# A hybrid attention, feed-forward and scan layer: fp32 feed-forward products written as fp32r terms

### What is the reference?

```python
x = x + attn_a(layernorm(x), ...)           # spin attention, tanh
x = x + ffn(layernorm(x), w_gate, w_up, w_down)
x = x + attn_b(layernorm(x), ...)           # state-space scan, 16 states
x = x + ffn(layernorm(x), w_gate, w_up, w_down)

def ffn(x, w_gate, w_up, w_down):           # D = 256, FF = 704
    h = silu(fp4_linear(x, w_gate)) * fp4_linear(x, w_up)
    return fp4_linear(h, w_down)
def fp4_linear(x, w):                       # blocks of 16 along the last dim
    return einsum('bsk,nk->bsn', fp4_quant_dequant(x), fp4_quant_dequant(w))
def fp4_quant_dequant(x):                   # scale = max|x| / 6 per block, then
    return GRID[searchsorted(MID, abs(x / scale))] * sign(x) * scale
```

### Which lines change?

The feed-forward weights, the transposed x and the transposed h are each stored as two fp32r tensors: a high half, which ScalarE writes as the copy out of PSUM, and a low half, which VectorE writes as the PSUM value less the high half. Each product becomes three: high by high, high by low, low by high. For the last chunk of down, which has 64 rows of data, rows 64 to 127 hold the same values again; the low half of the weights is written into rows 64 to 127 of the high tensor, so that two products do the work of three. The product of h with its inverse scale moves from VectorE to GpSimd, and the scales of the last tile are computed in two parts. GpSimd also writes the doubled 64 columns. In the scan stage |z| and relu(z) are summed on VectorE before the mean product instead of being two accumulated pairs of products, and the output product runs over 128 rows instead of 16. Buffers of x, h, their codes and transposes go from two to three. Attention's projection starts by pairs of tiles, half of its normalisation moves to VectorE, there are fewer dummy products at the start, and all five call lists are reordered.

```diff
-    WARM_UP = 4
+    WARM_UP = 3
+    DEPTH = 3
-        wguT, wdT = sb("wguT", [P, C, GU]), sb("wdT", [P, FC, D])
+        wgu_hi, wgu_lo = sb("wgu_hi", [P, C, GU], F32R), sb("wgu_lo", [P, C, GU], F32R)
+        wd_hi, wd_lo = sb("wd_hi", [P, FC, D], F32R), sb("wd_lo", [P, FC, D], F32R)
...
+            def twice(quantised, code, scale):
+                b0, b1 = FULL * P // BLK, FF // BLK
+                return nc.gpsimd.tensor_tensor(blocks(quantised[:, FF:FC * P]), blocks(code[:, FULL * P:FF].bitcast(BF16)),
+                                               per_block(scale[:, b0:b1], b1 - b0), ALU.mult)
...
+            def f_y(i):
+                n, part = divmod(i, 2)
+                s, at = n % DEPTH, PARTS[part]
+                b0, b1 = at.start // BLK, at.stop // BLK
+                pool.wait_ge(f_inv_done, scale_count(n, part))
+                nc.gpsimd.tensor_tensor(blocks(h[:, s, at]), blocks(h[:, s, at]), per_block(hinv[:, s, b0:b1], b1 - b0),
+                                        ALU.mult).then_inc(f_y_done, 1)
...
+            def w_lo(i):
+                whole, high, low = w_at(i)
+                dve.wait_ge(w_copied, i + 1)
+                if i >= 2 * N_GU and i % 2:
+
+                    n = FULL - HT_GROUPS[1][0]
+                    nc.vector.scalar_tensor_tensor(low[:, 0:n], whole[:, 0:n], UP_Q, high[:, 0:n].bitcast(F32), ALU.mult,
+                                                   ALU.subtract)
+                    low, whole, high = high[REST:P, n], whole[REST:P, n], high[REST:P, n]
+                nc.vector.scalar_tensor_tensor(low, whole, UP_Q, high.bitcast(F32), ALU.mult, ALU.subtract).then_inc(w_lo_done, 1)
+
+            def x_lo(n):
+                dve.wait_ge(x_T_done, n + 1)
+                nc.vector.scalar_tensor_tensor(xT_lo[:, n % DEPTH], S[0][:, 0:D].rearrange("p (c n) -> p c n", c=C), UP_Q,
+                                               xT_hi[:, n % DEPTH].bitcast(F32), ALU.mult, ALU.subtract).then_inc(x_lo_done, 1)
+
+            def f_lo(i):
+                n, j = divmod(i, 2)
+                c0, c1 = HT_GROUPS[j]
+                dve.wait_ge(f_hT_done, i + 1)
+                nc.vector.scalar_tensor_tensor(hT_lo[:, n % DEPTH, c0:c1], H[j][:, 0:(c1 - c0) * P].rearrange("p (c n) -> p c n", n=P), UP_Q,
+                                               hT_hi[:, n % DEPTH, c0:c1].bitcast(F32), ALU.mult, ALU.subtract).then_inc(f_lo_done, 1)
...
+            def s_sp(t):
+                dve.wait_ge(s_log_done, t + 1)
+                dve.wait_ge(s_z_read, C * t + C)
+                nc.vector.tensor_tensor(zabs[:, t % 2], zabs[:, t % 2], zrelu[:, t % 2], ALU.add).then_inc(s_sp_done, 1)
...
                 to = slice(j * BANK, min((j + 1) * BANK, GU))
-                for c in range(C):
-                    last = nc.tensor.matmul(gu_ps[:, to], xT[:, n % 2, c], wguT[:, c, to], start=(c == 0), stop=(c == C - 1))
+                terms = ((xT_hi, wgu_hi), (xT_hi, wgu_lo), (xT_lo, wgu_hi))
+                for k, (left, right) in enumerate(terms):
+                    for c in range(C):
+                        last = nc.tensor.matmul(gu_ps[:, to], left[:, n % DEPTH, c], right[:, c, to], start=(k == 0 and c == 0),
+                                                stop=(k == 2 and c == C - 1))
                 last.then_inc(f_gu_ready, 1)
...
                 for c in range(*HT_GROUPS[j]):
-                    rows = P if c < FULL else REST
-                    last = nc.tensor.matmul(DN[:, 0:D], hT[0:rows, n % 2, c], wdT[0:rows, c], start=(c == 0), stop=(c == FC - 1))
+                    terms = ((hT_hi, wd_hi), (hT_hi, wd_lo), (hT_lo, wd_hi)) if c < FULL else ((hT_hi, wd_hi), (hT_lo, wd_hi))
+                    for k, (left, right) in enumerate(terms):
+                        last = nc.tensor.matmul(DN[:, 0:D], left[:, n % DEPTH, c], right[:, c], start=(c == 0 and k == 0),
+                                                stop=(c == FULL and k == 1))
```

More of the change, by code:

```diff
@@ L211, in w_size, with w_at, scale_part, scale_count @@
             return GU_PIECES[k][1] * D if k < N_GU else FF
+        def w_at(i):
+            k, j = divmod(i, 2)
+            if k < N_GU:
+                t0, nt = GU_PIECES[k]
+                at = slice(t0 * P, (t0 + nt) * P)
+                return G[j][:, 0:nt * P], wgu_hi[:, j, at], wgu_lo[:, j, at]
+            r, c0, c1 = (k - N_GU) * P, *HT_GROUPS[j]
+            return S[1][:, 0:(c1 - c0) * P].rearrange("p (c n) -> p c n", n=P), wd_hi[:, c0:c1, r:r + P], wd_lo[:, c0:c1, r:r + P]
+        LAST = 2 * T - 1
+        def scale_part(k):
+            n, whole, first = min(k, LAST), slice(0, HB), PARTS[0].stop // BLK
+            if k < LAST:
+                return n, whole, 3 * n + 3
+            return (n, slice(0, first), 3 * n + 2) if k == LAST else (n, slice(first, HB), 3 * n + 3)
+        def scale_count(n, part):
+            return n + 1 + (part if n == LAST else 0)
         block = ctx.enter_context(nc.Block())
@@ L303, in f_q @@
                 n, part = divmod(i, 2)
-                s, at = n % 2, PARTS[part]
+                s, at = n % DEPTH, PARTS[part]
                 b0, b1 = at.start // BLK, at.stop // BLK
                 pool.wait_ge(f_shift_done, i + 1)
[L307 to L311, removed]
+                pool.wait_ge(f_s1_done, scale_count(n, part))
+                if n >= DEPTH:
+                    pool.wait_ge(f_hT_ready, i - 2 * DEPTH + 1)
+                last = nc.gpsimd.tensor_tensor(blocks(hq[:, s, at]), blocks(hk[:, s, at].bitcast(BF16)),
+                                               per_block(hs1[:, s, b0:b1], b1 - b0), ALU.mult)
+                if part == 1:
+                    last = twice(hq[:, s], hk[:, s], hs1[:, s])
+                last.then_inc(f_q_done, 1)
             def s_skip(t):
@@ L330, in _ @@
             nc.gpsimd.memset(mhalf_c[:], -0.5).then_inc(const_set, 1)
-            nc.gpsimd.memset(hq[:, :, FF:FC * P], 0.0).then_inc(pad_set, 1)
-            for k in range(N_GU, N_W):
-                nc.gpsimd.memset(wst[k][:, FF:FC * P], 0.0).then_inc(pad_set, 1)
+            nc.gpsimd.memset(hs[:], 0.0).then_inc(hs_zeroed, 1)
             pool.wait_ge(const_set, 3)
@@ L356, in _ @@
             x_q(2)
+            w_q(4)
+            x_q(3)
+            f_y(0)
+            f_y(1)
             f_q(0)
+            f_y(2)
+            f_y(3)
             f_q(1)
-            x_q(3)
             f_q(2)
+            f_y(4)
+            f_y(5)
             f_q(3)
+            f_q(4)
             s_veps(0)
             s_rstd(0)
+            f_y(6)
+            f_y(7)
+            f_q(5)
+            s_veps(1)
+            f_q(6)
+            s_rstd(1)
+            f_q(7)
             s_skip(0)
             s_skip_add(0)
[L366 to L369, removed]
+            s_veps(2)
             s_skip(1)
-            f_q(6)
+            s_rstd(2)
             x_veps(4)
             x_rstd(4)
-            f_q(7)
-            s_veps(2)
-            s_rstd(2)
+            s_skip(2)
             s_skip_add(1)
+            s_veps(3)
+            s_rstd(3)
             x_q(4)
+            s_skip_add(2)
             x_veps(5)
             x_rstd(5)
[L381 to L384, removed]
+            x_q(5)
             s_skip(3)
-            x_q(5)
-            s_skip_add(3)
             x_veps(6)
             x_rstd(6)
-            f_q(8)
+            s_skip_add(3)
             x_q(6)
@@ L393, in _ @@
             x_rstd(7)
+            f_y(8)
+            f_y(9)
+            f_q(8)
+            x_q(7)
             f_q(9)
-            x_q(7)
+            f_y(10)
+            f_y(11)
             f_q(10)
+            f_y(12)
+            f_y(13)
             f_q(11)
             f_q(12)
+            f_y(14)
             f_q(13)
             f_q(14)
+            f_y(15)
             f_q(15)
@@ L595, in _ @@
             a_stok(0)
             a_stok(1)
+            a_eT(0)
+            a_eT(1)
+            a_gi()
             a_exp(0)
+            w_code(1)
+            a_exp(1)
             a_probT(0)
+            a_probT(1)
             w_code(2)
+            a_exp(2)
+            w_code(3)
+            a_exp(3)
             w_copy(0)
-            a_exp(1)
             w_copy(1)
-            a_exp(2)
             a_tanh(0)
-            a_probT(1)
-            w_code(3)
+            a_tanh(1)
             a_probT(2)
@@ L623, in _ @@
             x_norm(2)
             f_silu(0)
-            w_copy(6)
             f_silu(1)
-            w_copy(7)
-            x_code(2)
-            x_T(1)
             f_silu(2)
             x_norm(3)
+            x_code(2)
+            x_code(3)
             f_silu(3)
+            x_T(2)
+            w_copy(7)
+            f_silu(4)
+            f_silu(5)
             f_code(0)
-            f_silu(4)
+            x_T(3)
+            f_silu(6)
+            f_code(1)
+            f_silu(7)
+            f_silu(8)
@@ L653, in _ @@
+            f_silu(11)
             f_hT(3)
-            f_code(5)
```

(333 more changed lines are left out.)

447 lines of the change are left out of this document (196 added, 251 removed).

### Where does the old version spend its time?

One profiled execution on the slowest core, in us unless ns is written; L12 is line 12 of the kernel. 1 busy time (PEld: TensorE's weight loads), 2 busy tenths in 40 slices (PEclk: granted clock), 3 DMA queues, 4 the chain that ended last, 5 costly groups with the idle time before them and its releaser, 6 DMA issues.

```text
span 132.2 us, 1777 instructions; the slowest of 8 cores (131.2 to 132.2 us)
## 1 busy us (share of the span) xinstructions
PE 123.0 (93%) x508; PEld 75.6 (57%) x508; DVE 87.7 (66%) x253; ACT 70.0 (53%) x161; POOL 47.0 (36%) x78
## 2 busy tenths in 40 slices
PE   5997889999887999999999999999999999999981
PEld 2444277667666454557467776564544755466760
DVE  0609998395798889565675857575598785758101
ACT  3153655487597855544167646264699534444020
POOL 3320055420916560434253456348215313140400
PEclk9999999999999999999999999999999999999999
DMA  3999800000000000000000000000000000010111
GB/s 112 199 282 319 301 3 0 0 5 0 0 2 0 2 0 0 0 5 0 2 0 0 0 0 5 2 0 0 0 0 2 0 0 0 0 44 0 40 40 40
DMA packets 2313, 4.65 MB, mean 35 GB/s; under 512 B 256, under 2 KB 768, under 8 KB 2304
## 3 DMA queue, kind: packets, MB, share of 16 engines
q1 hardware_dynamic: 2304, 4.54, 11.7%
HBM read 4.02 MB, written 0.52 MB: 34 GB/s over the span
## 4 chain that ended last, share of the span: by engine, by line
PE 81%; DVE 7%; ACT 6%; issue 2%; POOL 1%; POOLq 0%; ACTq 0%
PE gu_ps L1336 28%; PE dn_ps L1366 18%; PE gu_ps L1423 7%; PE side_ps L1221 5%; PE h_ps L1351 4%; PE side_ps L1262 4%; PE h_ps L1221 3%; PE side_ps L1418 2%; PE side_ps L1410 2%; DVE bias_x L762 1%; PE side_ps L1413 1%; PE dn_ps L1282 1%; PE side_ps L1400 1%; DVE sg L825 1%; ACT xn L417 1%
## 5 line engine op out<-in xcount | busy, mean ns | idle before, releaser
L1336 PE MATMUL gu_ps<-wguT,xT 128*128 128x512 f32 (+1 forms) x96 | 41.5, 565 | 0.2 <-ACT xT L510 0.2
L1366 PE MATMUL dn_ps<-wdT,hT 128*128 128x256 f32 (+1 forms) x96 | 25.0, 392 | 0.7 <-ACT hT L536 0.5
L1336 PEld LDWEIGHTS gu_ps<-wguT,xT 128*128 128x128 f32 x96 | 16.9, 190 | 14.6 <-issue 11.7
L310 POOL TENSOR_TENSOR hq<-hk,hs 128x512 f32<-128x512 bf16 (+1 forms) x16 | 12.5, 787 | 21.5 <-DVE hk L756 21.4
L1366 PEld LDWEIGHTS dn_ps<-wdT,hT 128*128 128x128 f32 (+1 forms) x96 | 16.4, 189 | 5.7 <-issue 2.7
L520 ACT ACTIVATE silu<-gu_ps 128x256 f32<-128x256 f32 (+1 forms) x24 | 8.6, 367 | 10.4 <-PE gu_ps L1336 9.4
L885 DVE SCALAR_TENSOR_TENSOR h<-silu,gu_ps 128x256 f32<-128x256 f32 (+1 forms) x24 | 9.4, 390 | 6.3 <-ACT silu L520 6.3
L536 ACT ACTIVATE hT<-h_ps 128x512 f32<-128x512 f32 (+1 forms) x16 | 7.7, 488 | 10.7 <-PE h_ps L1351 10.7
L284 POOL TENSOR_TENSOR wst<-wk,wscale 128x1024 f32<-128x1024 bf16 (+2 forms) x5 | 8.3, 1659 | 10.8 <-DVE wk L756 10.8
L1423 PE MATMUL gu_ps<-ident 128*128 128x512 f32 x14 | 9.3, 836 | 1.5 <-POOL ident L326 1.5
L925 DVE TENSOR_TENSOR X<-X,dn_ps 128x256 f32<-128x256 f32 x8 | 3.4, 420 | 11.0 <-PE dn_ps L1366 11.0
(11 more groups left out here) (113 smaller groups left out, 207.7 us busy)
## 6 DMA issues: line engine op xcount, KB each, us to landing
wst<-in_w_gate_up_dram SPq DMA_DIRECT2D x2, 512.0 KB, 8.0
wst<-in_w_down_dram SPq DMA_DIRECT2D x2, 352.0 KB, 10.2
X<-in_x_dram SPq DMA_DIRECT2D x2, 256.0 KB, 3.4
out_dram<-X SPq DMA_DIRECT2D x4, 128.0 KB, 1.8
wst<-in_w_gate_up_dram SPq DMA_DIRECT2D x1, 384.0 KB, 9.8
params<-in_small_dram SPq DMA_DIRECT2D x1, 275.0 KB, 6.3
wspT<-in_w_spin_t_dram SPq DMA_DIRECT2D x1, 256.0 KB, 6.1
wjT<-in_w_j_t_dram SPq DMA_DIRECT2D x1, 256.0 KB, 7.9
```

The source lines that it names most:

```text
L310: nc.gpsimd.tensor_tensor(blocks(hq[:, s, at]), blocks(hk[:, s, at].bitcast(BF16)), per_block(hs1[:, s, b0:b1], b1 - b0), ALU.mult).then_i ...
L1336: last = nc.tensor.matmul(gu_ps[:, to], xT[:, n % 2, c], wguT[:, c, to], start=(c == 0), stop=(c == C - 1))
L1366: last = nc.tensor.matmul(DN[:, 0:D], hT[0:rows, n % 2, c], wdT[0:rows, c], start=(c == 0), stop=(c == FC - 1))
```

### How fast was the old version?

| what | before |
|---|---|
| time, median of 3 runs | 133.91 us (133.87 to 134.0) |
| the profiled execution's own time, and its span | 133.94 us, 132.2 us |
| PE busy (matmul records) | 123.0 us, 93% (508) |
| PE weight loads busy | 75.6 us, 57% (508) |
| DVE busy (instructions) | 87.7 us, 66% (253) |
| ACT busy | 70.0 us, 53% (161) |
| POOL busy | 47.0 us, 36% (78) |
| chain that ended last, share of PE | 81% |
| of it gate/up products, down products | 28%, 18% |

### Faster or slower?

Change in run time: -12.8%.

The changed kernel takes 117.18 us (115.92 to 117.91, 4 runs) against 133.89 us (133.87 to 134.0, 4 runs): a ratio of 0.872, with a 95% interval of 0.865 to 0.879. The profiled execution took 117.1 us with a span of 115.2 us, at full granted clock on seven cores and 0.998 on the eighth. One of the four runs, that of 117.91 us, was disturbed and is not in the ratio.

The account below looks back on a forecast made before the run. The prediction took TensorE to bound the kernel from about 44 us, with VectorE the next limit. It summed 133.9 - 13 (stretch) + 2 (ahead of the first gate product) to about 123 us, predicting 122.5 us, range 117.5 to 128.

Parts of the forecast that it names:

- TensorE sets the pace from about 44 us: After 44 us the chain of waits runs through TensorE's products almost without a gap; work taken off there is time saved.
- An fp32r product costs a quarter: Feed-forward products: fp32r assumed at a quarter of fp32 time; gate and up 4.72 to 3.54 us, down 2.79 to 1.98.
- TensorE's 87 us become about 69: TensorE after 44 us: 15.9 us less over eight tiles, about 2 us more from merged mean products.
- VectorE is the next limit, the two must interleave, 75 us for what took 88: After 44 us: two engines with 65 to 69 us of work each interleave through fixed lists; 13 us gained.
- About 4 us of low halves ahead of the first gate product, 2 us on the path after the earlier start of attention: Before the first gate product: six low halves of weights on VectorE, about 4 us of work, 2 us counted as added.
- The tail: Last tile's end: its GpSimd product and low half add about 1 us, inside the 75 us.
- The way to the other side: Feed-forwards: fp32r product at two quarters of fp32 time adds 28 us, kernel near 158 us; slower overall given 0.06.

### Why the prediction missed

The forecast was 122.5 us with a range of 117.5 to 128; the kernel took 117.18 us. The direction was right, the size too small. In what follows the stretch is the time from the first gate product to the end of the span, and the head is what lies before it; both are medians of the eight cores where no core is named.

**The main cause.** TensorE bound the feed-forwards, and three fp32r products cost less than one fp32 product: 3.85 us in place of 4.72 for a tile's gate and up, 2.0 in place of 2.79 for its down. Put alone into the old kernel (the high parts added three times, no low halves) this took the time from 133.9 to 122.3 us; with fp32 products put back into the new kernel it took 129.07 us in place of 117.18. Of the 14.8 us by which the stretch shrank the terms are 11.5 us by the first of these runs and 11.7 us by the second. The rest, 3.1 to 3.3 us, came with the other changes together (summed mean products, new lists, h product on GpSimd, deeper buffers), which were not run one by one.

**"TensorE sets the pace from about 44 us": right.** Before, it was busy for 84.7 of the 88.6 us of the stretch, and 81% of the chain of waits was its own.

**"An fp32r product costs a quarter": nearly.** Six products of 512 columns took 1.40 us, 0.233 us each. Four records of the fp32 kernel, which are two products, took 1.72 us, so a quarter of one is 1.72 / 8 = 0.215 us: the fp32r product costs 9% more. The Trainium skill, page "FP8 and Floating Point Precision", section "TensorE Precision Notes", says that true FP32 takes four passes, of high and low parts. The trace agrees as far as times go: one fp32 product lasts as long as 3.7 fp32r ones (1.72 / 2 against 0.233 us).

**"TensorE's 87 us become about 69": right by luck.** The forecast began at 87 us, where TensorE was busy for 84.7, and took off 15.9 us for the terms and 2 for the merged mean products. The terms took 13.5 us of busy time off the old kernel (84.7 to 71.2), as the rows give: 8 x (0.87 + 0.79) = 13.3 us. The step from there to the 69.3 us of the changed kernel, with the mean products in it, is 1.9 us. The two errors cancel. Of the 13.5 us the stretch of the old kernel gained 11.5; the other 2.0 us became idle time of TensorE (3.9 us before, 5.9 after).

**"VectorE is the next limit, the two must interleave, 75 us for what took 88": close, 73.8 for 88.6.** The forecast gave 6 us to interleaving; TensorE idled for 4.5. The gain in the stretch was put at 13 us and was 14.8. Two runs show how tight the two engines sit. Without any low half (VectorE busy for 8.7 us less in the stretch) it stayed at 73.85 us; with the h product back on VectorE (8.1 us more) it grew by 8.1 us to 81.9. The move of that product to GpSimd thus keeps the gain of the terms: with it undone the kernel takes 125.89 us.

**"About 4 us of low halves ahead of the first gate product, 2 us on the path after the earlier start of attention": this step failed.** The first gate product started 3.0 us earlier in the median core (43.0 to 40.05) and 2.2 us earlier on the latest one (43.6 to 41.4), where 2 us later was forecast. That is an error of 4.2 us on the core that counts. Beside it stands the 1.8 us by which the stretch gained more than was put; the sum of the forecast's terms was 122.9 us, and the whole miss from there is 5.7. With the old start of attention put back the first gate product came at 42.35 us in place of 40.05, so 2.3 of the 3.0 us are due to that start: projecting each pair of tiles as soon as it is transposed, normalising on two engines, and fewer dummy products, not run apart. The chain of the kernel before shows why it counts. From 1.5 to 30.7 us it ran on TensorE, but for two short waits for ScalarE (1.10 and 0.79 us):

```profile
1.52 9.32 PE gu_ps L1423 x14
...
12.46 3.71 PE h_ps L1221 x8
...
28.91 1.74 PE dn_ps L1282 x8
30.68 0.50 DVE sg L825
```

In the changed kernel's slowest core the same part of the chain runs through the load of the weights and VectorE:

```profile
3.54 9.05 DMA wst<-in_w_gate_up_dram
12.61 1.22 DVE wmax L840
...
21.22 3.03 DVE wst L861
```

The low halves cost little: with none, the first gate product came at 39.4 us, 0.7 us sooner in the median core. On the latest core it came 1.8 us sooner (41.4 to 39.6), but there the last section's wait for GpSimd, which no core had in that run, is in the difference. The forecast charged VectorE's work at half its length and credited the start with next to nothing, without following the chain back past 30 us.

**The tail** was counted inside the 75 us; no run sets it apart.

**The way to the other side,** an fp32r product at two quarters of the fp32 time, was priced at 158 us. Its own terms give more: 133.9 + 28 is 162, and 160 with the mean products taken off. The products measured 0.233 us, about 1.1 quarters, so it did not come.

### What carries over to other kernels?

When work is taken off the limiting engine, add up the runner-up over the same stretch. Here both ended on the path in turn: 8.7 us less on VectorE gave nothing, and 8.1 us more cost 8.1, although VectorE idled for 11 us of the stretch. A run that removes work and sees no gain does not show that work can be added; only a run that adds it does, and that for the place in the list where it was put. And where the chain of waits runs nearly unbroken on one engine from the first us, an earlier start there is worth its length until another engine takes over the path (here 2.3 us): follow the chain to its beginning before pricing what lies ahead of a stage.

### What was not expected of the hardware?

**A VectorE instruction can stand still for nearly a whole GpSimd one.** In the kernel after, the same instruction took 3.11 us on one core and 0.95 us on another. Timelines of core 0, then of core 1, of VectorE and GpSimd (start us, us, instruction):

```profile
21.04 2.40 POOL L338 TENSOR_TENSOR sg<-stok,gi 128x1024 f32<-128x1024 f32 x1 [0.73 <-ACT gi L522]
21.14 3.11 DVE L861 SCALAR_TENSOR_TENSOR wst<-wst,winv 128x768 f32<-128x768 f32 x1
```

```profile
21.00 0.95 DVE L861 SCALAR_TENSOR_TENSOR wst<-wst,winv 128x768 f32<-128x768 f32 x1
...
21.53 2.62 POOL L338 TENSOR_TENSOR sg<-stok,gi 128x1024 f32<-128x1024 f32 x1 [1.70 <-ACT gi L522]
```

On core 0 GpSimd was first by 0.1 us, ended at 23.44, and VectorE ended 0.8 us later, about one length of its own instruction. On core 1 VectorE was first, and GpSimd took 0.2 us longer. The Trainium skill, page "SBUF — State Buffer", section "SBUF: two separate sides", calls the port pair that both share an exclusive lock that whoever starts first holds for the whole instruction, and names VectorE instructions with two SBUF inputs among those that need it, against a GpSimd one that reads SBUF. The trace agrees: both instructions here read two SBUF tensors.

The first gate product came at 41.42 us on core 0 and at 39.82 us on core 1, and the spans were 115.2 and 113.7 us. The order repeats in other runs. In the new kernel with fp32 products GpSimd was first on three cores, and their first gate product came at 40.75 to 41.34 us, that of the other five at 39.27 to 39.77; with one product for three it was 41.80 to 42.22 us on three such cores and 39.75 to 40.01 on the others. So the order of two engines moves a core by about 1 to 2 us. It does not set the metric alone: in the kernel after, core 4 was late too (41.06 us) with VectorE first, because scores came later, and core 2 took 114.8 us with the first gate product at 39.80.

**Less work for TensorE lowered its clock.** With one product in place of three the granted clock of the slowest core was below 1.00 in six of the seven stretches of ten us from 40 to 110, 0.66 and 0.67 in the lowest two (means between the levels of 1.2 and 2.4 GHz), and the kernel took 119.28 us, 2.1 us more than with all the products. TensorE was busy there for 6.2 and 7.0 of ten us from 40 to 60 us, where the changed kernel had it busy for 9.0 and 10.0 at a granted clock of 1.00.
